# Four transformer layers on one core: token mixtures gathered by expert, and stage openings laid beside the norms

### What does this kernel compute?

```python
# mixture of L0: 8 experts, each token takes the best one
logits = xf @ gate_w.T + gate_b
top1 = jnp.argmax(logits, axis=-1)
for e in range(8):
    h = relu(xf @ w1[e].T + b1[e])           # 128 -> 512
    y = h @ w2[e].T + b2[e]                  # 512 -> 128
    out = out + where((top1 == e)[:, None], y, 0)
# mixture of L1: softmax gate, two best experts, their shares scaled to sum 1
    acc = acc + (relu(xf @ w1e + b1e) @ w2e + b2e) * ce[:, None]
# quantized feed-forward of L2
h = fix8(x @ w1 + b1)                        # round to multiples of 1/256
y = interp(h, 33 points of exact gelu on [-4, 4]); y = h above 4, 0 below -4
out = fix8(fix8(y) @ w2 + b2)
```

### What was edited?

Both mixtures now compute each token only for the experts that it chose. From the gate a rank within its expert is worked out (matmuls with a triangle of ones), so every token has a row in a list sorted by expert, padded so that each expert begins at a tile of 128. GpSimd scatters the token rows to that list in HBM with indirect DMAs, the list is loaded as tiles (21 tiles for one choice, 35 for two), turned by TensorE, and each tile goes through one expert: ScalarE copies the first weights of the tile's expert (128 x 516) to a fixed buffer at a column offset read into a register, TensorE reads the second weights directly at an offset in a register. The results are stored, gathered back by indirect DMAs, weighed (two choices), turned and added. The zeroing of the list, the loads and the constants of the mixture run beside the norm. The 16-head attentions load weights, mask and the first two contexts, and set constants, beside the norm, and project and split the queries inside the main block. The quantized stage is unrolled with two sets of buffers: GpSimd's two passes go to VectorE and two of VectorE's to ScalarE, and the next chunk is begun before the last one is joined. The attention over latents orders a few instructions of its preparation differently.

```diff
@@ mixture @@
-
+    WS, W2 = 2 * HID + HT, HID + HT
+    CHOICES = 2 if top2 else 1
+    NS = TT * CHOICES + E - 1
+    GROUP = 4
+    NG = (NS + GROUP - 1) // GROUP
+    LOADS = [range(n, min(n + 2 * GROUP, NS)) for n in range(0, NS, 2 * GROUP)]
...
+        def load_first(sp):
+            sp.dma_start(gate_w[:, :], a[f"{layer}_gate_w"]).then_inc(gate_loaded, 16)
+            sp.dma_start(gate_b[:, :], a[f"{layer}_gate_b"].broadcast_to([D, E])).then_inc(gate_loaded, 16)
+            sp.wait_ge(const_made, 2)
+            sp.dma_start(slots_dram.rearrange("(k p) d -> p k d", p=D), bcast(zero_row[:, :], NS, 1)).then_inc(emptied, 16)
+            sp.dma_start(b1[:, :, :].rearrange("p e j -> p (e j)"), a[f"{layer}_b1"]).then_inc(gate_loaded, 16)
+            sp.dma_start(b2[:, :], a[f"{layer}_b2"]).then_inc(gate_loaded, 16)
+            sp.dma_start(by_expert[:, :, 0:HID], a[f"{layer}_w1"].rearrange("p (e c) -> p e c", e=E))\
+                .then_inc(weights_loaded, 16)
+            sp.dma_start(by_expert[:, :, W2:WS], a[f"{layer}_w2"].rearrange("p (e c) -> p e c", e=E))\
+                .then_inc(weights_loaded, 16)
+
+        def set_first(pool):
+            nc.gpsimd.memset(zero_row[:, :], 0.0).then_inc(const_made, 1)
...
+        norm(on_sync=load_first, on_pool=set_first)
...
-        with nc.Block() as block:
+                sp.wait_ge(s.scattered, all_moved)
+                for n, tiles in enumerate(LOADS):
+                    sp.dma_start(slots[:, tiles[0]:tiles[-1] + 1, :],
+                                 slots_dram[tiles[0] * D:(tiles[-1] + 1) * D].rearrange("(k p) d -> p k d", p=D))\
+                        .then_inc(slots_loaded, 16)
+                    sp.wait_ge(slots_loaded, 16 * n + 16)
+                for tiles in LOADS:
+                    sp.wait_ge(y_taken, (tiles[-1] + GROUP) // GROUP)
+                    sp.dma_start(y_dram[tiles[0] * D:(tiles[-1] + 1) * D].rearrange("(k p) d -> p k d", p=D),
+                                 y_rows[:, tiles[0]:tiles[-1] + 1, :]).then_inc(y_stored, 16)
+
+            @block.gpsimd
+            def _(pool):
+                pool.wait_ge(emptied, 16)
+                pool.wait_ge(x_rows_made, NCH)
+                pool.wait_ge(rows_ready, CHOICES)
+                for t in range(TT):
+                    for c in range(CHOICES):
+                        nc.gpsimd.indirect_dma_start(slots_dram, bass.IndirectOffsetOnAxis(row_of[:, c, t:t + 1], 0),
+                                                     x_rows[:, t, :], None).then_inc(s.scattered, 16)
+                pool.wait_ge(y_stored, 16 * len(LOADS))
+                for t in range(TT):
+                    for c in range(CHOICES):
+                        nc.gpsimd.indirect_dma_start(back[c][:, t, :], None, y_dram,
+                                                     bass.IndirectOffsetOnAxis(row_of[:, c, t:t + 1], 0))\
+                            .then_inc(s.gathered, 16)
+
             @block.tensor
...
+                def first_product(k):
+                    g = k // GROUP
+                    if k % GROUP == 0:
+                        pe.wait_ge(slots_T_made, g + 1)
+                    if k >= 3:
+                        pe.wait_ge(hidden_taken, k - 2)
+                    pe.wait_ge(weights_taken, k + 1)
+                    for j in range(HT):
+                        mm = nc.tensor.matmul(s.ps[:, 2 + k % 3, j * D:(j + 1) * D], weights[k % 3][:, j * D:(j + 1) * D],
+                                              slots_T[:, k, :], start=True, stop=True, skip_group_check=True)
+                    mm.then_inc(hidden_made, 1)
+
+                def second_product(k):
+                    g = k // GROUP
+                    if k % GROUP == 0 and g >= 2:
+                        pe.wait_ge(y_taken, g - 1)
+                    out = s.ps[:, 5 + g % 2, k % GROUP * D:(k % GROUP + 1) * D]
+                    nc.tensor.matmul(out, owner[:, k:k + 1].broadcast_to([E, D]), expert_bias[:, :], start=True, stop=False,
+                                     skip_group_check=True)
+                    at = pe.value_load(offset[0:1, k:k + 1], min_val=0, max_val=(E - 1) * WS)
+                    pe.wait_ge(hidden_taken, k + 1)
+                    for j in range(HT):
+                        mm = nc.tensor.matmul(out, hidden[k % 2][:, j, :], w12[:, bass.ds(at + W2 + j * D, D)],
+                                              start=False, stop=(j == HT - 1), skip_group_check=True)
+                    mm.then_inc(tile_done, 1)
+
+                def turn_slots(g):
+                    pe.wait_ge(slots_loaded, 16 * (g // 2) + 16)
+                    if g >= 2:
+                        pe.wait_ge(slots_T_made, g - 1)
+                    for i in range(in_group(g)):
...
+                pe.wait_ge(chosen, 1)
+                nc.tensor.matmul(s.ps[:, 4, 0:TT * E], earlier[:, :], sel[:, :, :].rearrange("p t e -> p (t e)"), start=True,
+                                 stop=False, skip_group_check=True)
+                for n in range(1, TT):
+                    mm = nc.tensor.matmul(s.ps[:, 4, n * E:TT * E], s.ones[:, :],
+                                          sel[:, 0:TT - n, :].rearrange("p t e -> p (t e)"), start=False,
+                                          stop=(n == TT - 1), skip_group_check=True)
+                mm.then_inc(ranked, 1)
...
+                for g in range(2):
+                    turn_slots(g)
+                pe.wait_ge(bias_blocks, 3)
+                pe.wait_ge(offset_ready, 1)
+                for k in range(NS + 1):
+                    if k < NS:
+                        first_product(k)
+                    if k:
+                        second_product(k - 1)
+                    if k % GROUP == 0 and k // GROUP + 2 < NG:
+                        turn_slots(k // GROUP + 2)
+
+                for c in range(NCH):
...
+                act.wait_ge(weights_loaded, 32)
+                act.wait_ge(bias_blocks, 2)
+                act.wait_ge(offset_ready, 1)
+                for k in range(NS):
+                    at = act.value_load(offset[0:1, k:k + 1], min_val=0, max_val=(E - 1) * WS)
+                    if k >= 3:
+                        act.wait_ge(tile_done, k - 2)
+                    nc.scalar.activation(weights[k % 3][:, :], w12[:, bass.ds(at, W2)], ACT.Copy).then_inc(weights_taken, 1)
...
+                def take_hidden(k):
+                    dve.wait_ge(hidden_made, k + 1)
+                    if k >= 2:
+                        dve.wait_ge(tile_done, k - 1)
+                    nc.vector.tensor_tensor(hidden[k % 2][:, :, :],
+                                            s.ps[:, 2 + k % 3, :].rearrange("p (j q) -> p j q", j=HT),
+                                            bcast(weights[k % 3][:, HID:W2], D, 2), ALU.max).then_inc(hidden_taken, 1)
+
+                def take_y(g):
...
+                for t in range(TT if top2 else 0):
+                    if t == 0:
+                        dve.wait_ge(s.gathered, all_moved)
+                    nc.vector.tensor_scalar(back[0][:, t, :], back[0][:, t, :], share[:, 0, t:t + 1], None, ALU.mult)\
+                        .then_inc(weighed, 1)
+                    dve.wait_ge(weighed, 2 * t + 1)
+                    nc.vector.scalar_tensor_tensor(back[0][:, t, :], back[1][:, t, :], share[:, 1, t:t + 1], back[0][:, t, :],
+                                                   ALU.mult, ALU.add).then_inc(weighed, 1)
+                for c in range(NCH):
+                    cols = s.x_T[:, c * GROUP * D:(c * GROUP + tokens(c)) * D]
+                    dve.wait_ge(back_turned, c + 1)
+                    nc.vector.tensor_tensor(cols, cols, s.ps[:, c, 0:tokens(c) * D], ALU.add).then_inc(added, 1)
 
         clear(nc, sems)
 
 
-def attention_16_heads(nc, s, a, layer, masked, biased):
```

```diff
@@ attention_16_heads @@
+        def load_first(sp):
+            sp.dma_start(wq[:, :], a[f"{layer}_WqT"]).then_inc(weights_loaded, 16)
+            sp.dma_start(wk[:, :], a[f"{layer}_WkT"]).then_inc(weights_loaded, 16)
+            sp.dma_start(wv[:, :], a[f"{layer}_WvT"]).then_inc(weights_loaded, 16)
+            if masked:
+                sp.dma_start(mask_i, a["mask_T"]).then_inc(mask_loaded, 16)
+            for b in range(2):
+                sp.dma_start(ctx_T[b][:, :, :], a["ctx_T"][b].rearrange("d (t p) -> d t p", t=KT))\
+                    .then_inc(ctx_loaded[b], 16)
+            sp.wait_ge(zeroed, 6)
...
+        norm(on_sync=load_first, on_pool=set_first, squares=heads_out[:, 3, :])
...
+            def store_terms(first, chunks):
+                sp.wait_ge(q_split, first + chunks)
+                cols = slice(first * CH, (first + chunks) * CH)
+                for k, part in enumerate((q_hi, q_hi, q_lo)):
+                    sp.dma_start(q_dram[k, :, cols], part[:, cols].bitcast(F32)).then_inc(terms_stored, 16)
```

```diff
@@ quantized @@
+            for c in range(NCH):
+                if c + 1 < NCH:
+                    hidden(c + 1)
```

(146 more changed lines are left out.)

509 lines of the change are left out of this document (263 added, 246 removed).

### What did one profiled run look like?

One profiled execution on the slowest core, in us unless ns is written; L12 is line 12 of the kernel. 1 busy time (PEld: TensorE's weight loads), 2 busy tenths in 40 slices (PEclk: granted clock), 3 DMA queues, 4 the chain that ended last, 5 costly groups with the idle time before them and its releaser, 6 DMA issues. The chain is left out here.

```text
span 4210.2 us, 97402 instructions
## 1 busy us (share of the span) xinstructions
PE 3663.7 (87%) x40674; PEld 2540.2 (60%) x40674; DVE 2620.1 (62%) x3681; ACT 2056.9 (49%) x3835; POOL 1103.8 (26%) x1043
## 2 busy tenths in 40 slices
PE   7789869999999799699999998256999999999988
PEld 4454437777777544377777776134666666666654
DVE  5634347777777233377777774446777887887751
ACT  3300026666666200156556664225777777777733
POOL 0000032222221100222222221213555555555530
PEclk8889879999999799799999999668999999999988
DMA  7810066655664100355555551010000000000000
GB/s 225 255 41 0 4 182 163 162 154 154 160 160 127 42 0 0 85 135 123 124 129 131 132 130 24 5 21 22 23 23 15 23 23 23 23 23 17 21 1 24
DMA packets 107986, 329.20 MB, mean 78 GB/s; under 512 B 54152, under 2 KB 55248, under 8 KB 107024
## 3 DMA queue, kind: packets, MB, share of 16 engines
q1 hardware_dynamic: 107567, 323.20, 29.0%
HBM read 168.20 MB, written 7.00 MB: 42 GB/s over the span
## 5 line engine op out<-in xcount | busy, mean ns | idle before, releaser
L1817 POOL TENSOR_TENSOR l_S<-l_S,l_shift 125x448 f32<-125x448 f32 (+1 forms) x416 | 461.1, 1148 | 329.2 <-ACT l_shift L2049 326.7
L1198 ACT ACTIVATE L1a_probs<-ps 125x448 f32<-125x448 f32 x768 | 383.7, 544 | 202.1 <-PE ps L1108 188.6
L1198 ACT ACTIVATE L2a_probs<-ps 125x448 f32<-125x448 f32 x768 | 383.1, 544 | 201.7 <-PE ps L1108 188.3
L1231 DVE TENSOR_REDUCE L2a_chunk_max<-ps 112x1 f32<-112x1000 f32 x256 | 300.8, 1196 | 142.5 <-PE ps L1071 142.1
L1231 DVE TENSOR_REDUCE L1a_chunk_max<-ps 112x1 f32<-112x1000 f32 x256 | 300.9, 1196 | 134.0 <-PE ps L1071 133.3
L1927 PE MATMUL ps<-l_S,l_z 125*128 125x448 f32 x768 | 342.9, 543 | 0.0
L2030 ACT ACTIVATE ctx_stats<-ps 125x512 f32<-125x512 f32 (+1 forms) x416 | 248.3, 597 | 180.6 <-PE ps L1875 171.5
L2095 DVE TENSOR_REDUCE l_norms<-ctx_stats 125x8 f32<-125x512 f32 (+1 forms) x416 | 268.2, 675 | 78.3 <-ACT ctx_stats L2030 78.2
L1071 PE MATMUL ps<-L1a_keys,L1a_queries 98*112 98x500 f32 x768 | 265.4, 428 | 49.9 <-DVE L1a_chunk_max L1231 20.5
L1071 PE MATMUL ps<-L2a_keys,L2a_queries 96*112 96x500 f32 x768 | 264.7, 427 | 48.2 <-DVE L2a_chunk_max L1231 20.7
L2121 DVE SCALAR_TENSOR_TENSOR l_S<-ps,l_neg_cols,l_inv_norms 125x448 f32<-125x448 f32 x384 | 256.2, 680 | 80.1 <-PE ps L1896 75.6
(11 more groups left out here) (399 smaller groups left out, 7581.9 us busy)
## 6 DMA issues: line engine op xcount, KB each, us to landing
L1a_keys<-L1a_k_hi SPq DMA_DIRECT2D x256, 187.5 KB
L2a_keys<-L2a_k_hi SPq DMA_DIRECT2D x256, 187.5 KB, 3.6
a_ctx_T<-in_ctx_T SPq DMA_DIRECT2D x32, 750.0 KB, 10.8
xn<-L_valid SPq DMA_DIRECT2D x32, 750.0 KB, 7.7
L1a_ctx_T<-in_ctx_T SPq DMA_DIRECT2D x32, 750.0 KB, 6.2
L1a_keys<-L1a_k_lo SPq DMA_DIRECT2D x128, 187.5 KB
L2a_ctx_T<-in_ctx_T SPq DMA_DIRECT2D x32, 750.0 KB, 6.4
L2a_keys<-L2a_k_lo SPq DMA_DIRECT2D x128, 187.5 KB, 4.1
```

What stands on the lines that cost most here:

```text
L1198: nc.scalar.activation(probs[t % NPR][:, h * HQ // 2:(h + 1) * HQ // 2], s.ps[0:KP, i % 3, 0:HQ // 2], ACT.Exp).then_inc(probs_made, 1)
L1231: ins = nc.vector.tensor_reduce(chunk_max[:, n, 0:1], product, AX.XY, ALU.max)
L1817: nc.gpsimd.tensor_tensor(S[b % 2][0:r, t, :], S[b % 2][0:r, t, :], shift[0:r, :], ALU.add)\
```

### What were the times without the change?

| what | value |
|---|---|
| median of three executions | 4,218.62 us |
| the profiled execution's own time | 4,211.92 us |
| its span in the trace | 4,210.2 us |
| TensorE busy | 3,663.7 us (87%) |
| TensorE weight loads | 2,540.2 us (60%) |
| VectorE busy | 2,620.1 us (62%) |
| ScalarE busy | 2,056.9 us (49%) |
| GpSimd busy | 1,103.8 us (26%) |
| mean granted TensorE clock | 0.935 of full |
| DMA | 329.20 MB, 78 GB/s over the span |

### What was predicted before the run?

It took TensorE's dense products to fill the mixtures, with GpSimd's row moves then added on the path. Gains of 129 + 64 + 60 + 44 - 25 = 272 us off 4,218.6 gave 3,947 us, between 3,870 and 4,035.

### What happened to the run time?

Change in run time: -7.9%.

The changed kernel took 3,886.38 us (median of four executions, 3,884.69 to 3,892.52) where the kernel before, on the same chip, took 4,219.01 us. The ratio is 0.9211, with a 95% interval of 0.9195 to 0.9227: 332.6 us less. The profiled execution took 3,887.87 us, its span is 3,886.1 us, 324.1 less than the span before.

The account below looks back on a forecast made before the run.

Parts of the forecast that it names:

- fewer products in the mixtures: Both mixtures: sorted tokens need 21 and 35 tiles instead of every expert over all tokens; gains of 129 and 64 us.
- the part ahead of the first scatter: Opening of each mixture: gate, ranks and norm stay near 45 us in the first and 50 in the second.
- the tiles: TensorE's products in the mixtures: 2.8 us per tile of 128 tokens, so 59 us and 98 us.
- the moves: GpSimd's scatters and gathers in the mixtures, on the path: 1.2 us each, so 34 and 67 us.
- the landing, loading and weighing around them: Around the row moves: about 10 us of landing, load and store per mixture; weighing had no term.
- the 25 us held back for register reads and clock: Allowance against the gain: register reads on TensorE and a clock falling during the moves may cost 25 us in all.
- The quantized stage: Quantized stage: VectorE about 16 us per chunk, neighbouring chunks overlapping; about 95 us instead of 156, a gain of 60.
- The openings of the 16-head attentions: Two 16-head attentions: loading keys and weights beside the norm frees about 22 us in each, 44 us together.

### Why was the prediction right, and where it was off?

The forecast was 3,947 us with a range from 3,870 to 4,035; 3,886 lies in it, near its low end. The sum was 272 us of gain; the spans show 324.

**The main cause, fewer products in the mixtures, was right.** The step was: nine products of 128 columns and a transpose per tile of 128 sorted tokens, 21 and 35 tiles, in place of every expert over every token. Measured, the tile loops take 54 and 88 us; in the kernel before the dense loops took 225 and 233 us (268 to 493 and 1,477 to 1,710, with TensorE busy for 221 and 229 of them). With both dense mixtures put back whole and all else left as changed the kernel took 4,101 us, 215 us of the 333. The traces divide it: the products gave 171 and 145 us, moving the rows and what belongs to it took back 50 and 93, and the part ahead of them, norm and gate, gave 23 and 15. So the two mixtures gained 143 and 67 us, forecast 129 and 64. No run altered the number of products alone.

**That these forecasts came so near is in part luck.** Four terms of the mixtures missed and partly cancel: the part ahead of the first scatter (13 and 7 us less than forecast), the tiles (5 and 10 less), the moves (1 and 3 more), and the landing, loading and weighing around them (6 and 13 more).

**The overlap of the mixtures' opening with the norm was left out.** Norm, gate and ranks were put at 45 and 50 us; they took 31.6 and 42.6. With the loads and constants moved behind the norm they took 43.5 and 51.8 us, so 45 and 50 fit a kernel without that overlap, and the term that was put at nothing is worth 11.3 and 9.3 us of the two mixtures.

**A tile was priced a little too high.** 2.8 us per tile was the estimate; it is 2.40 us, plus 0.44 for a group of transposes every fourth tile, so 54 and 88 us instead of 59 and 98. The price came from products of the kernel before at 0.30 us each, in a stretch (250.0 to 259.6 us) with a granted clock of 0.74; the tile loop ran at 0.96, and at 1.00 from 300 us on, where a product takes 0.27. The same 32 products over the bias took 9.97 us at 0.71 and 9.08 at 0.78 in the changed kernel.

**The moves were priced right.** 1.2 us each was a guess that no row carried; 1.26 us from one to the next was measured, 34.8 and 69.8 us in all for 34 and 67 forecast. They do lie on the path: until the sorted rows have come TensorE stands idle for 12.4 us in the first mixture and 29.4 us in the second, and behind the tile loops again for 21.7 and 40.0 us. This is why the second mixture gains half of what the first does: 35 tiles instead of 21 and 56 moves instead of 28. What stands around the moves was put at 10 us per mixture and took 15.7 and 22.8; in the second, VectorE's weighing of the two choices alone, which had no term, is 8.2 us of it (1,469.1 to 1,477.3). From the start of the last scatter to the load that waited for it (266.04 to 268.28) are 2.24 us. The Trainium skill, "DMA: Bandwidth & Descriptors", section "Anatomy of one DMA — SWDGE (gpsimd) path", gives about 2.0 us fixed and bytes / 436e3 for a DMA from GpSimd, an estimate of 2.15 us for these 64 KB, and with that the trace agrees; but a row of such DMAs advances at 1.26 us each here, so only the last one's completion is seen.

**Of the 25 us held back for register reads and clock, about 5 were spent.** This step failed. With the column offsets written as constants on both engines in place of the values read from memory, which leaves out the tile's true expert and none of the work, the second tile loop took 88.3 us, with the reads 88.2: the reads cost nothing. In TensorE's program the read stands ahead of the wait for VectorE's result, so it can pass while earlier products still run (this reason is read from the code, only the price is measured). The clock does fall: the granted clock was 0.53 while the rows came back, and the first transposes after the wait took 1.97 us for two groups at 0.50, where a group later took 0.60. That is half the full clock, 1.2 GHz against 2.4. The first products behind them took 2.04 and 1.85 us, later ones 1.06; the excess of such instructions at the head of the two tile loops adds up to an estimate of 3 and 2 us. While the rows come back TensorE has only 3.25 us of work in 25, and the loop behind the scatters runs at 0.96. The Trainium skill, "TensorE: Matmul & The Clock Gate", "Part 1: The HAM clock gate (the "warmup" mystery)", says that the engine drops to 1.2 GHz when idle and comes back under load; the trace agrees, and it costs little where the slow stretch holds little work.

**The attention over latents was left out: 29 us.** The prediction gave its reordered lines no term. This was its largest miss. The stage's opening held two waits of ScalarE ahead of work of its own that could have gone first. With the old order of squares and roots alone put back the stage took 20.1 us more (the kernel 3,912.65 us), with the normalizing of batch 1 alone put back ahead of batch 0 it took 7.1 us more (one execution, in a stage that varies by 3.7).

**The quantized stage gained 42 us, not 60.** VectorE's passes were sized right (2.0 and 1.1 us, 64.7 us in all), but with neighbouring chunks overlapping the stage was put at 95 us; it took 114. Beside a norm of 20.5 us and these passes 95 leaves VectorE some 10 us of waiting; it waited 28. The waits are 7.6 us while the first chunks fill the pipeline, 6.1 for the last chunk's output products, 7.9 for the other three chunks' output products, and 5.9 in chunks 2 and 3 for ScalarE, which itself waited 12.58 and 11.81 us for hidden products that TensorE issues behind an earlier chunk's output products. With those hidden products moved ahead the stage took 107.0 us; the rest of the waits was not tested.

**The openings of the 16-head attentions came out as forecast:** 44 us forecast, 23.7 and 19.3 measured. The first exponentials start 82.5 us after the mixture's end instead of 105.4, and 72.8 instead of 92.8; from the first to the last exponential the loops took 796.4 and 796.1 us, before 796.5 and 795.4. The 66 us that the forecast looked at are only the first part of these openings. ScalarE's first exponentials in the kernel before and in the changed one:

```profile
598.67 1.98 ACT L1198 ACTIVATE L1a_probs<-ps 125x448 f32<-125x448 f32 x4
1802.63 1.89 ACT L1198 ACTIVATE L2a_probs<-ps 125x448 f32<-125x448 f32 x4
436.36 1.88 ACT L1338 ACTIVATE L1a_probs<-ps 125x448 f32<-125x448 f32 x4
1552.24 1.89 ACT L1338 ACTIVATE L2a_probs<-ps 125x448 f32<-125x448 f32 x4
```

That it is the loading beside the norm was not tested by itself: the change also projects and splits the queries inside the main block, and no run tells the two apart.

So the sum missed by 52 us: 29 left out, 25 held back as a term of its own (the 5 spent lie in the mixtures' lengths), 17 more in the mixtures, and against it 18 too much in the quantized stage and 1 in the 16-head attentions; the rest is 3.2 us less in the routed stage and 3.8 more in the first attention, where nothing was changed and where executions differ by that much.

### What carries over to other kernels?

Count products before and after, and price what the sorting adds as a serial row of moves on the path: here 2.40 us per tile of 128 tokens and 1.26 us per move of 128 rows. Take the price of a product from a stretch whose granted clock is that of the place where it will run. Give every part of a change a term, also the small ones: loads and constants beside the norm were worth 20.6 us in the two mixtures. Top-2 of 8 still gained, but only half of what top-1 did. When a diff reorders a few lines on an in-order engine at a stage's opening, follow the loop of waits through them; two such edits were worth 27 us, a little more than one attention opening gained. A pipeline two deep has a fill, a drain and an issue order on every engine: look for the product that is issued behind another chunk's result.

### What did the runs show that was not expected?

- A column offset read from memory into a register, once per tile on TensorE and on ScalarE, cost nothing measurable: a tile takes 2.39 or 2.40 us with it and without.
- Gathers and scatters issued by GpSimd cost nearly the same, 0.94 to 0.98 us each (the first scatter of a row of them 1.19 and 1.04) with 0.30 us between them, whichever way the rows go.
- Reordering alone took ScalarE's pace in the latents' preparation from one pair of tiles every 8.5 to 9.4 us to one every 3.4 to 3.8 us.
